# Four attention stages, two normalisations and the expert retrieval of a twelve-stage decoder rewritten

### What is the reference?

```python
# layer 0, cross attention: bias per head and distance, key mask per sequence
scores = q @ k.T + rel_bias;  p = softmax(masked(scores, mask))
# layer 0 feed-forward, layer 2 cross attention: a normalisation of a normalisation
xn = layer_norm(x);  xn = rms_or_layer_norm(xn) * g (+ b)
# layer 1, attention: 16 heads of 64, windowed mask, heads mixed and projected out
q, k, v = split(xn @ w_qkv);  o = mix_heads(softmax(0.125 * q @ k.T + window) @ v) @ w_out + b_out
#   the first token attends to nothing: its row is v[0] @ w_out + b_out
# layers 1 and 3, cross attention: 16 heads of 8
# layer 3, feed-forward: product keys
s, i = top_k(q @ keys, 8)          # two sides, 32 keys each, 8 heads
o = gelu(x @ key_in[idx]) * softmax(top_k(sx + sy, 8));  out = o @ key_out[idx]
```

### What was edited?

`normed` takes one level; a second one (`again`) is worked into the reciprocal root of the first, as the variance of a normalised row is known from its own. The layer 1 attention gets a function of its own, `mixed_attention`: the product with the probabilities is taken of the normalised tokens (`normal`), the folded matrices are applied after it, GpSimd weighs the probabilities and takes the maximum from half of them. In `narrow_attention` the maximum is turned in bank 0 of `B`, which is filled last. With a bias VectorE adds bias and key mask in two passes, and GpSimd makes no `term`. In `expert_retrieval` the similarities are split in three bf16 parts (ScalarE rounds, GpSimd subtracts) and the logits are three bf16 matmuls.

```diff
-def normed(nc, layer, x, outT, consts, kinds=(("ln", LN_EPS),), z_out=None, z_add=None, gain=None, shift=None):
+def normed(nc, layer, x, outT, consts, kind="ln", eps=LN_EPS, again=None, z_out=None, z_add=None, gain=None, shift=None):
...
+                elif again is not None:
+                    nc.gpsimd.tensor_scalar(spread[:, k, :], mv[:, k, :, 1], 1.0 + again, eps * again,
+                                            ALU.mult, ALU.add).then_inc(spread_ready, 1)
+                    pool.wait_ge(spread_ready, n + 1)
...
+            def kept(n, k):
+                to = z_out[:, n * GB:(n + 1) * GB, :]
+                if own_z:
+                    dve.wait_ge(first_ready, 2 * n + 2)
+                    for j in range(GB):
+                        nc.vector.tensor_scalar(z_out[:, n * GB + j, :], x[:, n * GB + j, :], mv[:, k, j, 0:1],
...
+def mixed_attention(nc, layer, x, w, consts, folded, scale):
...
+            def turn(n):
+                for k in range(2):
+                    u = 2 * n + k
+                    pe.wait_ge(weight_ready, u + 1)
+                    wait(pe, prT_ready, u - 1)
+                    for g in range(4):
+                        last = nc.tensor.transpose(T[k][:, part(g)], pr[:, u % RING, g, :], consts["ident"][:, :])
+                    last.then_inc(t_full, 1)
...
+            def gathered(n):
+                b, j = divmod(n, J)
+                for k in range(2):
+                    u = 2 * n + k
+                    pe.wait_ge(prT_ready, u + 1)
+                    wait(pe, rT_ready, u - 1)
+                    nc.tensor.matmul(R[k][:, :], normal[:, b % KEPT, :],
+                                     prT[:, u % TURNED, :, :].rearrange("p g j -> p (g j)"),
+                                     start=True, stop=True).then_inc(r_full, 1)
+            def project(n):
+                b, j = divmod(n, J)
+                pe.wait_ge(rT_ready, 2 * n + 2)
+                if j == 0:
+                    wait(pe, out_ready, b)
+                for c in range(8 * j, 8 * j + 8):
+                    last = nc.tensor.matmul(Y[:, 0:P], rT[:, b % 2, c, :], folded[:, part(c)], start=(c == 0),
+                                            stop=(c == HEADS - 1))
+                    if c == 0:
+                        nc.tensor.matmul(Y[0:1, 0:P], zs[:, b % KEPT, 0:1], folded[:, part(HEADS)], start=False, stop=False)
+                last.then_inc(half_done, 1)
...
+            def lessened(n, k):
+                u = 2 * n + k
+                dve.wait_ge(mx_ready, u + 1)
+                nc.vector.tensor_tensor(pr[:, u % RING, :, :], pr[:, u % RING, :, :],
+                                        mx[:, u % 4, :].unsqueeze(2).to_broadcast([P, 4, P]),
+                                        ALU.subtract).then_inc(less_ready[k], 1)
...
+            def totalled(n, k):
+                u = 2 * n + k
+                dve.wait_ge(exp_ready, u + 1)
+                wait(dve, weight_ready, u - 3)
+                nc.vector.tensor_reduce(rz[:, u % 4, :], pr[:, u % RING, :, :], AX.X, ALU.add).then_inc(sum_ready, 1)
+                dve.wait_ge(sum_ready, u + 1)
+                nc.vector.reciprocal(rz[:, u % 4, :], rz[:, u % 4, :]).then_inc(inverse_ready, 1)
+                dve.wait_ge(inverse_ready, u + 1)
+                nc.vector.tensor_scalar(rz[:, u % 4, :], rz[:, u % 4, :], w["rows"], None, ALU.mult).then_inc(rz_ready, 1)
...
+            def weighed(n, k):
+                u = 2 * n + k
+                pool.wait_ge(rz_ready, u + 1)
+                nc.gpsimd.tensor_tensor(pr[:, u % RING, :, :], pr[:, u % RING, :, :],
+                                        rz[:, u % 4, :].unsqueeze(2).to_broadcast([P, 4, P]),
+                                        ALU.mult).then_inc(weight_ready, 1)
...
+            def lessened(n, k):
+                u = 2 * n + k
+                pool.wait_ge(mx_ready, u + 1)
+                nc.gpsimd.tensor_tensor(pr[:, u % RING, :, :], pr[:, u % RING, :, :],
+                                        mx[:, u % 4, :].unsqueeze(2).to_broadcast([P, 4, P]),
+                                        ALU.subtract).then_inc(less_ready[k], 1)
...
-            def biased(b):
-                for a in range(2):
-                    wait(pool, sum_ready, 2 * (b - 2) + a + 1)
-                    for h in range(2):
-                        mine = slice(8 * h + 4 * a, 8 * h + 4 * a + 4)
-                        last = nc.gpsimd.tensor_tensor(
-                            term[:, b % 2, mine, :], keyed["bias"][:, mine, :],
-                            keyed["gone"][:, b * P:(b + 1) * P].unsqueeze(1).to_broadcast([P, SIDE, P]), ALU.add)
-                    last.then_inc(term_ready, 1)
...
-                wait(pe, on_ready, b - 1)
-                if b == 0 and folded:
-                    pe.wait_ge(shift_ready, 1)
-                nc.tensor.transpose(Q[:, part(2)], peak[:, b % 2, :, :].rearrange("p r c -> p (r c)"),
+                wait(pe, exp_ready, b * SIDE)
+                nc.tensor.transpose(B[:, 0, part(0)], peak[:, b % 2, :, :].rearrange("p r c -> p (r c)"),
...
+                order = list(range(1, SIDE)) + [0]
...
+                for r in order:
+                    if r == 0:
+                        pe.wait_ge(peak_ready, b + 1)
                     nc.tensor.matmul(B[:, r, :], kT[rows(r), b % 3, :],
                                      qT[rows(r), b % 3, 4 * (r % 2):4 * (r % 2) + 4, :],
                                      start=not (causal or keyed), stop=False)
-                pe.wait_ge(peak_ready, b + 1)
...
-                wait(pe, peak_ready, min(b + 2, NB))
+                if b == 0 and folded:
+                    pe.wait_ge(shift_ready, 1)
...
-                    nc.scalar.copy(peakT[:, b % 2, :], Q[:, part(2)]).then_inc(peak_ready, 1)
+                    nc.scalar.copy(peakT[:, b % 2, :], B[:, 0, part(0)]).then_inc(peak_ready, 1)
...
-                    dve.wait_ge(term_ready, 2 * b + a + 1)
                     wait(dve, mx_ready, 2 * b + a)
-                    mine = term[:, b % 2, :, :].rearrange("p (h a j) k -> p a h j k", h=2, a=2)[:, a, :, :, :]
+                    mine = keyed["bias"].rearrange("p (h a j) k -> p a h j k", h=2, a=2)[:, a, :, :, :]
                     total = sums[:, :, :].rearrange("p h (j k) -> p h j k", k=P)
+                    flat = sums[:, :, :].rearrange("p h (j k) -> p (h j) k", k=P)
                     nc.vector.tensor_tensor(total, source, mine, ALU.add).then_inc(sum_ready, 1)
                     dve.wait_ge(sum_ready, 2 * b + a + 1)
+                    nc.vector.tensor_tensor(flat, flat, keyed["gone"][:, b * P:(b + 1) * P].unsqueeze(1)
+                                            .to_broadcast([P, EIGHT, P]), ALU.add).then_inc(masked_ready, 1)
+                    dve.wait_ge(masked_ready, 2 * b + a + 1)
...
+                if has(b):
+                    pool.wait_ge(middle_ready, b + 1)
+                    nc.gpsimd.tensor_tensor(thirds[:, b % 4, 2, :, :], rest[:, :, :], thirds[:, b % 4, 1, :, :],
+                                            ALU.subtract).then_inc(low_ready, 1)
...
+                if has(b + 1):
+                    pool.wait_ge(high_ready, b + 2)
+                    wait(pool, low_ready, b + 1)
+                    nc.gpsimd.tensor_tensor(rest[:, :, :], simsT[:, (b + 1) % 2, :, :], thirds[:, (b + 1) % 4, 0, :, :],
+                                            ALU.subtract).then_inc(rest_ready, 1)
...
-                for i in range(2):
-                    rows = slice(64 * i, 64 * i + 64)
-                    last = nc.tensor.matmul(A[:, i, :], simsT[rows, b % 4, p % 4, :], w["pick"][rows, half(p)],
-                                            start=True, stop=True)
+                for third in range(3):
+                    for i in range(2):
+                        rows = slice(64 * i, 64 * i + 64)
+                        last = nc.tensor.matmul(A[:, i, :], thirds[rows, b % 4, third, p % 4, :], pickb[rows, half(p)],
+                                                start=(third == 0), stop=(third == 2))
...
+                    if p == 2 and has(t):
+                        act.wait_ge(rest_ready, t + 1)
+                        wait(act, logit_full, PAIR * (t - 3))
+                        nc.scalar.copy(thirds[:, t % 4, 1, :, :], rest[:, :, :]).then_inc(middle_ready, 1)
...
+                        act.wait_ge(turned_ready, n + 1)
                         wait(act, logit_full, PAIR * (n - 3))
-                        nc.scalar.copy(simsT[:, n % 4, :, :], Y[:, :].rearrange("p (c j) -> p c j", j=P)
-                                       ).then_inc(turned_ready, 1)
+                        nc.scalar.copy(thirds[:, n % 4, 0, :, :], simsT[:, n % 2, :, :]).then_inc(high_ready, 1)
...
-            normed(nc, "L0f_norm", x, zT, consts, kinds=[("ln", LN_EPS), ("rms", eps)], z_out=z, gain=w["n1"])
+            normed(nc, "L0f_norm", x, zT, consts, again=eps, z_out=z, gain=w["n1"])
...
```

(139 more changed lines are left out.)

232 lines of the change are left out of this document (218 added, 14 removed).

### What did one profiled run look like?

One profiled execution on the slowest core, in us unless ns is written; L12 is line 12 of the kernel. 1 busy time (PEld: TensorE's weight loads), 2 busy tenths in 40 slices (PEclk: granted clock), 3 DMA queues, 4 the chain that ended last, 5 costly groups with the idle time before them and its releaser, 6 DMA issues. The chain is left out here.

```text
span 3158.2 us, 61010 instructions
## 1 busy us (share of the span) xinstructions
PE 2740.7 (87%) x22236; PEld 1948.6 (62%) x22252; DVE 2119.8 (67%) x5172; ACT 1182.6 (37%) x2374; POOL 1024.3 (32%) x1297
## 2 busy tenths in 40 slices
PE   8588498898998979999999598798998496999998
PEld 6366365556886746666787476533887375455555
DVE  3277465347997656665677797398867565688885
ACT  3233133324554432221566365200700142655554
POOL 1177454100001410000455454166501643344441
PEclk9899699898999989999999799899998698999999
DMA  1100000000002033333100100020096000000000
GB/s 61 40 2 2 30 2 2 1 4 1 0 0 84 3 70 98 99 100 96 39 2 2 65 7 5 9 54 0 2 251 181 13 26 2 1 1 1 1 1 14
DMA packets 47889, 108.32 MB, mean 34 GB/s; under 512 B 5632, under 2 KB 10256, under 8 KB 46096
## 3 DMA queue, kind: packets, MB, share of 16 engines
q1 hardware_dynamic: 47632, 104.87, 11.5%
HBM read 99.06 MB, written 5.78 MB: 33 GB/s over the span
## 5 line engine op out<-in xcount | busy, mean ns | idle before, releaser
L3074 POOL TENSOR_TENSOR L3f_spots<-L3f_spots,L3f_value 128x256 bf16<-128x256 bf16 x256 | 168.6, 694 | 262.9 <-DVE L3f_spots L3232 262.9
L3186 ACT ACTIVATE L3f_expd<-L3f_A,L3f_offset 128x512 f32<-128x512 f32 x256 | 161.9, 684 | 136.3 <-PE L3f_A L3094 136.3
L3250 DVE SCALAR_TENSOR_TENSOR L3f_gated<-L3f_B,L3f_expd 128x1024 f32<-128x1024 f32 x128 | 156.7, 1224 | 67.4 <-ACT L3f_expd L3186 58.9
L2138 DVE TENSOR_TENSOR L1f_h<-L1f_gate,L1f_up_ps 128x512 f32<-128x512 f32 x132 | 90.8, 688 | 134.6 <-ACT L1f_gate L2043 115.4
L2011 PEld LDWEIGHTS L1f_y<-weights,L1f_h 128*128 128x128 f32 x1056 | 137.9, 193 | 63.5 <-issue 57.0
L2043 ACT ACTIVATE L1f_gate<-L1f_gate_ps 128x512 f32<-128x512 f32 x132 | 78.8, 597 | 242.8 <-PE L1f_gate_ps L1997 242.6
L3094 PE MATMUL L3f_A<-weights,L3f_simsT 64*128 64x512 f32 x512 | 147.3, 650 | 6.1 <-ACT L3f_expd L3186 6.1
L2011 PE MATMUL L1f_y<-weights,L1f_h 128*128 128x128 f32 x1056 | 138.8, 276 | 4.5 <-DVE L1f_h L2149 4.4
L3114 PE MATMUL L3f_W<-ident,L3f_gated 128*128 128x128 f32 x1024 | 141.3, 281 | 1.2 <-DVE L3f_gated L3250 1.2
L1997 PE MATMUL L1f_gate_ps<-zT,weights 128*128 128x512 f32 x264 | 137.3, 602 | 0.0
L1999 PE MATMUL L1f_up_ps<-zT,weights 128*128 128x512 f32 x264 | 136.6, 599 | 0.0
(11 more groups left out here) (670 smaller groups left out, 7170.9 us busy)
## 6 DMA issues: line engine op xcount, KB each, us to landing
L1f_share<-shares SPq DMA_DIRECT2D x128, 256.0 KB, 3.5
L2f_out_share<-head_shares SPq DMA_DIRECT2D x128, 256.0 KB, 7.2
weights<-in_w_L_ffn SPq DMA_DIRECT2D x1, 6432.0 KB, 18.0
weights<-in_w_L_ffn SPq DMA_DIRECT2D x1, 4644.0 KB, 14.9
head_shares<-L2f_values_turnedw SPq DMA_DIRECT2D x16, 256.0 KB, 5.1
weights<-in_w_L_ffn SPq DMA_DIRECT2D x1, 2837.0 KB, 10.3
weights<-in_w_L_attn SPq DMA_DIRECT2D x1, 2244.5 KB, 8.2
weights<-in_w_L_attn SPq DMA_DIRECT2D x1, 2112.0 KB, 8.7
```

Of the source, the lines that this page charges most:

```text
L2138: v.tensor_tensor(h[:, n % RING, :], gate[:, n % SRING, :], Up[n % 2][:, :], ALU.mult).then_inc(product_ready, 1)
L3074: nc.gpsimd.tensor_tensor(spots[:, g, :, :], spots[:, g, :, :], value[:, g, :].unsqueeze(1).to_broadcast([P, nk, K]), ALU.mult).then_inc(s ...
L3186: nc.scalar.activation(expd[:, p % 2, i, :], A[:, i, :], ACT.Exp, bias=offset[:, b % 2, h:h + 1]).then_inc(exp_ready, 1)
L3250: v.scalar_tensor_tensor(gated[:, p % 2, :, :], B[:, :, :], K + 0.5, expd[:, p % 2, :, :], ALU.is_gt, ALU.mult).then_inc(gated_ready, 1)
```

### What were the times without the change?

| | |
|---|---|
| three runs, us | 3156.97, 3145.69, 3152.62; median 3152.62 |
| the profiled execution | 3159.94 us, span 3158.2 us, granted TensorE clock 0.932 |
| busy, share of the span | PE 87%, DVE 67%, ACT 37%, POOL 32%, weight loads (PEld) 62% |
| PE, slices 9 to 12 (711 to 1026 us, layer 1 attention) | 8 9 9 8 tenths; DVE there 7 9 9 7, POOL 0 0 0 1 |
| PE, slices 19 to 21 (1500 to 1737 us, layer 2 attention) | 9 9 9 tenths; DVE there 6 7 7, POOL 5 4 5 |
| PE, slices 35 to 39 (2763 us to the end, expert retrieval) | 9 9 9 9 8 tenths; DVE there 8 8 8 8 5 |

### Faster or slower?

New time over old: 0.9936, so faster.

| | before | after |
|---|---|---|
| median, us (five runs each) | 3152.62 (3145.69 to 3158.35) | 3131.55 (3128.22 to 3135.43) |
| ratio after to before | | 0.9936, 95% interval 0.9916 to 0.9957 |
| profiled execution, us; span | 3159.94; 3158.2 | 3135.43; 3133.6 |
| busy, share of the span | PE 87%, DVE 67%, ACT 37%, POOL 32% | PE 87%, DVE 66%, ACT 38%, POOL 35% |
| granted TensorE clock | 0.932 | 0.923 |

A forecast was written before the change was run, and what follows sets the result against it. Twelve stages run one after another, so gains add; in the layer 1 attention TensorE is busy nine tenths of full slices, VectorE too. Savings of 38, 14, 9, 7 and 5 us make 73, taken as 72: 3081 us, range 3035 to 3122.

The forecast's parts named there:

- Layer 1 attention, expected 38 us less: Layer 1 attention: folded projection, work moved to GpSimd and no separate normalisation were to save about 38 us.
- nearly the same matmul count: Layer 1 attention: layer 2's was said to have nearly as many matmuls, its scores taking 210 us against 243.
- The separate normalisation, priced at 8 us: Ahead of the layer 1 attention: dropping its separate normalisation was estimated to save 8 us net.
- Cross attention with bias, expected 5 us less: Cross attention with bias: moving the maximum to another bank, less the added VectorE passes, was to save 5 us net.
- 21.5 us of waits off: Cross attention with bias: moving the maximum into another bank was to remove 21.5 us of TensorE waits.
- The term of 39 us for the pass: Cross attention with bias: VectorE takes 32 more passes of 1.22 us, 39 us, some given back by GpSimd's absence.
- Expert retrieval, expected 14 us less: Expert retrieval: three bf16 passes replacing one fp32 pair of logits were to save 14 us net of extra ScalarE copies.
- Three bf16 passes: Expert retrieval logits: three bf16 passes in a row estimated at 0.85 us, against about 1.15 us for the fp32 pair.
- the estimate of 18: Expert retrieval: 0.3 us saved on about 60 of 128 steps where VectorE waits for the exponential, 18 us.
- Normalisations, expected 9 and 7 us: Double normalisations: dropping the second level was estimated to save 9 us in layer 2 and about 7 in layer 0.

### Why was the prediction wrong?

**Main cause.** The gain stopped at 21 us for two reasons. The rewritten layer 1 attention, expected to bring 38 us, brought nothing (+3.6 us in the traces): TensorE was busy for 238.5 of 242 us of it before and for 232.8 of 247 after, so its work hardly fell. With the old attention put back, all else changed, the kernel took 3125.7 us against 3131.6, or 0.9919 of the kernel before against 0.9936. And the cross attentions of layers 1 and 3, for which nothing was expected, became 11.4 and 12.8 us longer, since one of four score matmuls that had run side by side (the one in the first 32 of TensorE's rows, row group 0) was put behind a ScalarE copy. With the old bank and order put back in the stages without bias the kernel took 3115.0 us, 0.9883 of the kernel before instead of 0.9936. What gain there is comes from the expert retrieval (16.9 us), two normalisations (15.6) and the cross attention with bias (9.5).

**Layer 1 attention, expected 38 us less: wrong.** The step that failed was to take the layer 2 attention as the model, with "nearly the same matmul count", which no row of the prediction counts. The product with the probabilities and the projections around it take 116.3 us of TensorE in the new function (product with the tokens 54.7, projection 56.3, first token 5.3), but in layer 2 only 92.0: value projection 31.6, product with the values 31.7, whose heads of 64 columns run side by side, output projection 28.7. Mixing the heads makes each head's value 128 wide, so the projection has 16 matmuls a sequence where layer 2 has 8. In all, TensorE worked 232.8 us in the new scores stretch against 208.3 in layer 2's, and stood still for 14.2 us against 1.7: 24.6 us more work and 12.5 more idle time, which together are the 37 us between the two stretches. Most of the idle time, 11.7 us, lies before the turn of the normalised tokens: they share one bank with queries and keys, and the turn starts when ScalarE has copied the keys out of it. Layer 2 uses two banks there and has 1.0 us; no run gives the new function a second bank. Against the old attention the replaced part fell from 139.0 to 120.5 us, and the query and key projections (58.8 to 67.7 us for the same 480 records) and those 11.7 us took it back. The separate normalisation, priced at 8 us, made the stretch ahead of the scores 5.8 us shorter, and the one behind them grew by 4.2. VectorE fell from 226 to 182 us there and gave no time back. That TensorE sets the pace of the new function was tested: with half of the projection left out, TensorE's work in it fell by 24.1 us and the scores stretch by 23.9. For the old one it is argued from its 99% busy time.

**Cross attentions of layers 1 and 3: not in the sum.** Only the wait that the move of the maximum removes was looked for, and the new order of the matmuls was passed over. Four matmuls of 32 rows each ran side by side in 1.14 us before; with row group 0 last and behind the copy of the maximum, one of its records ran alone for 0.59 us, and each block took 0.85 us more. A kernel with the old bank and only the new order, its wait for the copy included, kept the longer stages (121.9 and 126.4 us), so the order is the cause.

The Trainium skill, page "TensorE: Matmul & The Clock Gate", section "Why this matters for your kernels", says that small matmuls in distinct row groups run concurrently, and that one of 32 rows alone takes as long as one of 128. The trace agrees with both: eight records of 32x512 with a median of 640 ns each ended within 1.14 us, and one of them alone took 0.59 us, as did records of 128 rows and 512 columns (593 ns on the mean in layer 1).

**Cross attention with bias, expected 5 us less: right way, size off.** Its scores took 9.5 us less. With the two passes kept and the maximum back in its old bank they took 171.0 us against 156.3, so the move is worth 14.7 us; with the move kept and GpSimd adding again they took 149.1, so the second VectorE pass costs 7.2. The terms on record do not give 5 us less: 21.5 us of waits off and 39 of passes on are 17.5 more, and the 22 that must come back are nowhere worked out. Of the waits, 21.5 us for VectorE's division went, but in the new bank TensorE's matmul waits 14.1 us for the maximum itself. The term of 39 us for the pass was its busy time, not its price: VectorE had been busy for 105 of 135 us and could take most of it, ending at 129.6. Without GpSimd's additions its two small instructions in each block also fell, from 892 to 176 and from 1187 to 177 ns (medians; the second is a subtraction), 27.6 us in 16 blocks.

The Trainium skill, page "SBUF — State Buffer", section "Who interferes with whom", says that a VectorE instruction with two SBUF inputs contends with a GpSimd one that reads SBUF, and one with at most one SBUF input, outside the two-port modes, does not. The traces agree in two places: that subtraction has two SBUF inputs, and the bias pass, with its scores from PSUM, took 1.22 us with GpSimd adding and without. The other small instruction has one SBUF input and was slowed too; whether it ran in a two-port mode no run shows.

**Expert retrieval, expected 14 us less: right.** It took 16.9 us less from the first logits to the end. Three bf16 passes were estimated at 0.85 us a step and took 0.83, and VectorE's wait for the exponential fell by 18.4 us (57.6 to 39.2), as the estimate of 18 had it. That the two agree is luck in part: the estimate took 0.3 us off 60 waits, while the trace has 38 waits before and 40 after, and each became about 0.5 us shorter (1.52 to 0.98 us on the mean).

**Normalisations, expected 9 and 7 us: right.** The stretches that hold them, in layers 2 and 0, took 8.5 and 7.1 us less.

In sum, the two failed items, the layer 1 attention and the cross attentions of layers 1 and 3, are worth 42 and 24 us. Against them stand some 7 us more than expected from the stage with bias and the retrieval, and about 10 us from the start and untouched stretches, part of it scatter, which no run isolates. The range, up to 3122 us, had room for one of the two: without any gain in the layer 1 attention the sum gives 3119 us. The 24 us that were not in the sum put the result outside it, and without them the kernel took 3115.0 us.

### What carries over to other kernels?

Before one stage is taken as the model for another, count the matmuls of both by shape, and remember that what one TensorE-bound stage hands to other engines gives back no time. A change that moves a tile to another bank may reorder the instructions around it: small matmuls that run side by side in row groups are worth keeping together, and what depends on a copy belongs behind all of them. The price of an extra pass is read against the engine's idle time in that stage, and not from its length alone.

### What did the runs show of the hardware?

A VectorE instruction of 16 elements with two SBUF inputs took 177 ns (median) without GpSimd's additions and 1.19 us while GpSimd added two tiles from SBUF, while passes of 1024 elements with one input in PSUM stayed at 1.22 us. With VectorE making the mask pass from two SBUF inputs some of GpSimd's instructions lost: its expansion of the queries kept its median of 1.04 us, but single ones took up to 2.02, and the mean from 160 to 295 us went from 1.04 to 1.39.

In the stage with bias, from 160 to 295 us, the granted TensorE clock was 0.95 on the mean in both kernels in which the engine stood still for up to 1.7 or 2.1 us in a block before the turn of the maximum, waiting for VectorE's division, and 0.99 to 1.00 in both without that wait. It is a matter of spells at the lower level: before the change the clock was full (2.4 GHz) from 205 to 216 us, with 1.72 us of such idle time from 203.8 and again from 214.7 us, then half of it (1.2 GHz) from 217 to 220 us, and the bias matmuls there lasted 0.63 us each instead of 0.40. Busy time by stretch in the kernel before (columns: stretch, its length, busy us and instructions of PE, PEld, DVE, ACT, POOL, then clock, DMA share, GB/s):

```profile
205.00:216.00 11.00, 9.08 (x138) 7.17 (x138) 8.99 (x14) 3.97 (x10) 8.09 (x9) 1.00 0.01 1
...
217.00:218.00 1.00, 1.00 (x4) 0.77 (x3) 0.97 (x2) 0.00 (x0) 0.00 (x0) 0.50 0.00 0
```
